# Four tiles' loads of x and mask issued one or two units later on the SyncE queue

### What does this kernel compute?

```python
h = jnp.maximum(_layernorm(x, axis=-1), 0.0)
A = (adj != 0)
for l in range(5):
    m = jnp.einsum('bnd,de->bne', h, weight[l])
    agg = jnp.einsum('bij,bid->bjd', A, m)
    h = _gru_cell(agg, h, w_ih, w_hh, b_ih, b_hh)   # r, z: sigmoid; n: tanh
return x + h * nodemask[..., None]
```

### What was edited?

The unit in which load_ends of tile t is issued was ends[t] - 6 for every tile up to 13. Now, for t below 12, it is moved on while that unit also transposes a first state, loads adjacency or stores.

```diff
-    fetching = {ends[t] - FETCH: [t] for t in ends if t < TILES - 2}
+    fetching = {}
+    for t in range(TILES - 2):
+        K = ends[t] - FETCH
+        if t < starts[-1]:
+            while K in tile_at_stage[5] or K in tile_at_stage[3] or K in storing:
+                K += 1
+        fetching.setdefault(K, []).append(t)
```

### What does the profiler show before the change?

The page is one execution under the profiler, slowest core; times in us unless marked ns, Lnnn a source line. Parts: engine busy times, 40 slices in busy tenths (PEclk is TensorE's granted clock), DMA queues, the critical chain, the costliest instruction groups (busy, mean ns, idle before and its releaser), DMA issues.

```text
span 367.8 us, 6593 instructions
## 1 busy us (share of the span) xinstructions
PE 359.3 (98%) x2141; PEld 182.5 (50%) x2141; DVE 320.2 (87%) x587; ACT 299.7 (81%) x505; POOL 270.8 (74%) x270
## 2 busy tenths in 40 slices
PE   8999999999999999999999999999899999999993
PEld 4554554545455555554545555555455455555551
DVE  4888989898989999989989999998978988777786
ACT  5988998998879989898878979899786776777773
POOL 3687789878677879788556987878755787655696
PEclk9999999999999999999999999999999999999999
DMA  8634456667555585767732565563935334388322
GB/s 247 212 57 86 88 118 113 134 155 142 143 87 117 121 182 127 144 148 145 191 84 59 121 143 144 108 164 84 204 102 144 57 86 88 57 200 181 69 67 86
DMA packets 108657, 46.04 MB, mean 125 GB/s; under 512 B 97744, under 2 KB 98384, under 8 KB 108624
## 3 DMA queue, kind: packets, MB, share of 16 engines
q1 hardware_dynamic: 108480, 45.50, 55.7%
q10 hardware_dynamic: 144, 0.13, 0.1%
HBM read 17.57 MB, written 4.19 MB: 59 GB/s over the span
## 4 chain that ended last, share of the span: by engine, by line
PE 83%; DMA 4%; POOL 4%; DVE 3%; SPq 2%; issue 2%; ACT 1%; DVEq 0%; POOLq 0%
PE ps_r L314 8%; PE ps_z L316 8%; PE ps_z L314 8%; PE ps_r L316 8%; PE ps_r L315 8%; PE ps_z L315 8%; PE ps_s L383 4%; PE ps_s L384 4%; PE ps_in L316 4%; PE ps_hn L316 4%; PE ps_hn L314 4%; PE ps_in L315 4%; PE ps_in L314 4%; PE ps_hn L315 4%; DMA nat<-hp 2%
## 5 line engine op out<-in xcount | busy, mean ns | idle before, releaser
L877 POOL TENSOR_TENSOR zh<-z,h 128x512 f32<-128x512 f32 x80 | 101.7, 1271 | 73.1 <-ACT z L517 72.6
L511 ACT ACTIVATE r<-ps_r,b_sum,unscale 128x512 f32<-128x512 f32 x80 | 62.2, 777 | 38.8 <-PE ps_r L316 38.3
L882 POOL TENSOR_TENSOR hp<-h,hp 128x512 f16<-128x512 f32 x64 | 74.0, 1157 | 0.5 <-ACT hp L532 0.5
L526 ACT ACTIVATE ps_in<-ps_in,b_ih,unscale 128x512 f32<-128x512 f32 x79 | 59.3, 751 | 18.0 <-DVE ps_in L670 16.8
L664 DVE SCALAR_TENSOR_TENSOR rhn<-ps_hn,b_hn,r 128x512 f32<-128x512 f32 x80 | 59.9, 748 | 10.9 <-ACT r L511 10.4
L670 DVE TENSOR_TENSOR ps_in<-ps_in,rhn 128x512 f32<-128x512 f32 x80 | 56.0, 700 | 12.7 <-PE ps_in L316 7.1
L517 ACT ACTIVATE z<-ps_z,b_sum,unscale 128x512 f32<-128x512 f32 x80 | 61.6, 769 | 0.0
L681 DVE TENSOR_TENSOR h<-zh,ps_in 128x512 f32<-128x512 f32 x78 | 53.6, 688 | 8.9 <-POOL zh L877 1.0
L676 DVE SCALAR_TENSOR_TENSOR ps_in<-z,ps_in 128x512 f32<-128x512 f32 x78 | 53.9, 692 | 6.6 <-ACT ps_in L526 6.6
L658 DVE TENSOR_TENSOR s_lo<-ps_s,s_hi 128x512 f16<-128x512 f32 x80 | 54.4, 680 | 0.6 <-ACT s_hi L505 0.6
L505 ACT CAST s_hi<-ps_s 128x512 f16<-128x512 f32 x80 | 46.6, 582 | 0.8 <-PE ps_s L384 0.8
(11 more groups left out here) (127 smaller groups left out, 752.2 us busy)
## 6 DMA issues: line engine op xcount, KB each, us to landing
x_in<-in_x SPq DMA_DIRECT2D x16, 256.0 KB, 3.7
adj_in<-in_adj SPq DMA_DIRECT2D x16, 256.0 KB, 4.0
x_out<-in_xT SPq DMA_DIRECT2D x16, 256.0 KB, 3.1
mask_in<-in_mask_row SPq DMA_DIRECT2D x16, 256.0 KB, 3.9
out<-x_out SPq DMA_DIRECT2D x15, 256.0 KB, 2.3
nat<-hp SPq DMA_TRANSPOSE x64, 3.1
fold_in<-in_fold_lhs SPq DMA_DIRECT2D x1, 320.0 KB, 3.9
hp<-nat SPq DMA_TRANSPOSE x15, 3.3
```

Of the source, the lines that this page charges most:

```text
L511: nc.scalar.activation(r[:], ps_r[:], ACT.Sigmoid, bias=b_sum[:, 0:1], scale=unscale[:, 0:1]).then_inc(r_done, 1)
L526: nc.scalar.activation(ps_in[K % 2][:], ps_in[K % 2][:], ACT.Tanh, bias=b_ih[:, 2:3], scale=unscale[:, 0:1]).then_inc(n_done, 1)
L877: nc.gpsimd.tensor_tensor(zh[:, K % 2], z[:, K % 2], h[:, t % RING], ALU.mult).then_inc(zh_done, 1)
L882: nc.gpsimd.tensor_tensor(h_lo(t), h[:, t % RING], h_hi(t), ALU.subtract).then_inc(h_lo_done, 1)
```

### What were the times without the change?

| what | value |
|---|---|
| time, median of 3 runs (range) | 370.14 us (370.11 to 370.66) |
| span of the profiled execution | 367.8 us, at a granted TensorE clock of 0.998 |
| PE (matmuls) busy | 359.3 us, 98% |
| DVE / ACT / POOL busy | 320.2 / 299.7 / 270.8 us |
| hardware DMA queue q1, share of 16 engines | 55.7% |
| chain that ended last: PE, DMA, SPq | 83%, 4%, 2% |

### Faster or slower?

Change in run time: -0.37%.

The kernel after the change takes 369.25 us (median of 16 runs, 368.27 to 369.72), beside 370.50 us for the kernel before in the same series. The ratio is 0.9963, with a 95% interval of 0.9952 to 0.9975: 1.4 us less, between 0.9 and 1.8 us. The profiled span went from 367.8 to 366.3 us. PE's busy time hardly moved (359.3 to 358.9 us).

A forecast was written before the change was run, and what follows sets the result against it. The prediction took TensorE, busy for 98% of the span, as the bound, with only its stalls to win back. It summed 370.14 - 1.0 (longer wait) - 0.1 (shorter) = 369.0 us, range 368.5 to 370.2 us.

The forecast's parts named there:

- its waits on the transposes: Two points where TensorE's aggregation waits for a transposed state, 1.2 us in all; only these could be won back.
- the long wait: Unit 54: TensorE idle 1.03 us for a transpose issued behind tile 9's loads; moving them would win back the whole 1.0 us.
- even with an unchanged 4.87 us: Unit 54's transpose, issued 1.1 us earlier at 259.79 us, would land at 264.66 us, about when TensorE is ready.
- the short wait: Unit 11, behind tile 0's loads: 0.2 us waiting for GpSimd's state, not the queue; less traffic would win 0.1 us.
- The transposes around the moved loads: Near the moved loads: released by a later state, with more slack than the one that waited, so a slowdown was held unlikely.
- the way to a slower time that was held unlikely: Moved 512 KB beside a later transpose with small slack: 1.3 us late, twice, nothing won, 371.2 us; slower by over 0.2%: 0.05.
- the pause: VectorE and GpSimd catch up while TensorE waits; losing this may cost some gain, so the range reaches nearly the time before.

### Why was the prediction right on the time, and what it had wrong on the wait?

The main cause of the measured gain: the 512 KB of tile 9's loads (of x and mask, moved from unit 54 to 56) no longer run ahead of the one transpose that TensorE was waiting for. It landed 4.9 us after its issue in the kernel before and 3.4 us in the kernel after, and the wait that it made, 1.2 us, is gone. Taking the bytes away is enough: with two loads of 8 KB left in that place, which hold the queue as long, there was no wait and the ratio was 0.9949. With only tile 9's loads moved the kernel took 0.9962 of the time before, as with the whole change (0.9963); with all but tile 9's moved, 0.9991, with an interval that holds 1.

- **TensorE is the limit, and only its waits on the transposes can be won back.** Right. It is busy for 98% of both spans, and the two waits that went, 1.19 and 0.33 us by the starts of the matmuls, are the 1.5 us between the spans.
- **Taking the two issues off the queue ends the long wait by itself, "even with an unchanged 4.87 us" to landing.** The arithmetic holds: in the kernel after, the transpose is issued at 259.43 us, and 4.87 us more is 264.30 us, 0.06 us behind the 264.24 us at which TensorE starts on it. As an account of the wait it missed, since it put the queue time first and the bytes second. With the small loads the queue was held 1.06 us as before, the transpose landed in 3.1 us, and nothing was lost (0.9949). With the real loads issued by ScalarE the queue was free, but the 4.87 us did not stay: the transpose took 5.9 us, and the wait was back, with 1.1 us of idle time (ratio 1.0019). Of the 2.6 us by which the transpose now lands sooner, measured against TensorE's matmuls, 1.5 us are a shorter way to landing and 1.1 us an earlier issue. The queue time did not matter as long as it stayed within the spare time: four small loads, 2.0 us of queue, made TensorE 0.40 us late. That the bytes left alone in their place, with the queue freed and nothing else changed, would still make a wait was not shown.
- **The longer wait is worth 1.0 us, the shorter 0.1 us.** Both are undersized. They were taken from the idle time of the waits view, which counts from the modelled end of the matmul ahead. Between the starts of the matmuls the waits cost 1.19 and 0.33 us. For the short wait less traffic was named as the cause, and the transpose does land sooner there, after 3.0 us in place of 3.6 us. The forecast gain was 1.1 us, the measured one 1.4 us (0.9 to 1.8).
- **The transposes around the moved loads have more slack, so nothing new appears.** No wait shows behind the loads of tiles 9, 10 and 11. For tiles 9 and 10 this is not slack but absence: their units belong to a last layer, and no running state is transposed from 263.40 to 285.09 us. For tile 0 it holds only in part: the transpose behind its loads landed in 3.1 us where they had not been moved, and in 4.1, 4.2, 4.3, 5.5, 5.9 and 6.0 us in six profiles with them moved. In the three longest TensorE stood idle for 0.3, 0.6 and 0.7 us (0.4, 0.8 and 0.9 us by the starts of the matmuls). This is the way to a slower time that was held unlikely, a moved load running beside a transpose with little slack; it came true in part, in three of six profiles. The move of tile 0 trades a wait of 0.3 us for one that comes and goes; the ratio of the other three moves together, 0.9991, doesn't tell it from nothing. The price given to that way, 371.2 us, does not follow from its terms either: 1.3 us twice over 370.14 us would be 372.7 us, and the transpose here landed 1.1 us late, not 1.3 us (at 265.76 us, where TensorE was ready at 264.63 us).
- **Part of the gain may be lost because VectorE and GpSimd miss the pause.** Not seen: in the kernel after TensorE has one wait of 1.2 us at the start and one of 0.2 us, and none is new. VectorE's wait for PE's ps_in fell from 7.1 to 5.5 us, so the pause is gone, and TensorE lost nothing by it.

What the Trainium skill says in "Trainium Kernel Development and Optimization", Key Constraints, bears on the run in which ScalarE issued the loads: DMAs issued from SyncE, ScalarE and GpSimd run on the same 16 DMA engines and interleave, and issuing from several engines saves only the sequencer's issue time. The trace agrees: the issue time was saved, and the transpose took 5.9 us all the same.

Open: whether the loads from ScalarE slow the transpose more than those from SyncE (5.9 against 4.9 us) by the queue they come from, by standing up to 1 us further ahead, or by the late transpose of the first state's halves ahead of it, which took 6.7 us. These were not tried apart. Why the transpose behind tile 0's loads takes 4.1 us in one execution and 6.0 us in another was not tried either.

### What carries over to other kernels?

When the limiting engine waits for a small DMA, take its issue time and its time to landing apart, and compare the second with that of its quiet neighbours: 4.9 us beside 3.1 us came here of large loads ahead of it. Putting them behind it helped; issuing them from a second queue, in the one way tried, did not. The place chosen for tile 9's loads here, in a last layer, has no transpose of a running state behind it for over 20 us. Among several moves of one kind, look for the one that ends a wait of the limiting engine; the other three together moved nothing that could be measured. Read the cost of a wait from the starts of the instructions around it, not from the idle time alone.

### What did the runs show of the hardware?

- 512 KB in two loads ahead of a 128x1024 f16 DMA transpose went with 1.3 to 2.8 us more to landing (4.7 and 4.9 us, and 5.9 us with the loads from ScalarE, against 3.1 to 3.4 us). With the same loads right behind it, it took 3.2 us. The store and the transpose next in the queue were late as well (5.6 and 5.0 us against 2.5 and 3.1 us).
- Issuing a load of 8 KB holds the queue as long as one of 256 KB: two small ones 1.06 us together, the two large ones 0.57 and 0.44 us.
- One place in the program gave 4.1 to 6.0 us for the same transpose in different executions, with the same instructions ahead of it. A wait near the edge of the slack is then there in some executions only.
